# Decoder layer with routed experts: fp32 products in place of split operands, and a new order of a step's work

**Trace summary.** The page is one execution under the profiler, slowest core; times in us unless marked ns, Lnnn a source line. Parts: engine busy times, 40 slices in busy tenths (PEclk is TensorE's granted clock), DMA queues, the critical chain, the costliest instruction groups (busy, mean ns, idle before and its releaser), DMA issues.

```text
span 348.3 us, 7894 instructions
## 1 busy us (share of the span) xinstructions
PE 290.9 (84%) x2002; PEld 247.4 (71%) x2003; DVE 238.1 (68%) x871; ACT 182.4 (52%) x578; POOL 220.5 (63%) x415
## 2 busy tenths in 40 slices
PE   0877999998998989898988989898988869578970
PEld 0867788886777888887867778888876657466750
DVE  2426367886777777777877777778774776777770
ACT  3152656647473746456474737465554445466730
POOL 2426363766768585857768686868657317777772
PEclk9988899999999999999999999999999998999996
DMA  7805376515243251615243342516041053566630
GB/s 242 341 0 208 123 289 284 202 54 181 66 166 106 126 174 70 219 30 201 53 179 75 156 117 114 193 56 218 29 180 29 0 128 107 150 199 188 209 105 15
DMA packets 16150, 48.62 MB, mean 140 GB/s; under 512 B 2567, under 2 KB 10759, under 8 KB 13824
## 3 DMA queue, kind: packets, MB, share of 16 engines
q1 hardware_dynamic: 12480, 39.15, 33.7%
q0 software_dynamic: 3504, 8.96, 7.4%
q10 hardware_dynamic: 144, 0.26, 0.2%
HBM read 39.40 MB, written 9.38 MB: 140 GB/s over the span
## 4 chain that ended last, share of the span: by engine, by line
PE 27%; issue 21%; POOL 19%; DVE 16%; ACT 8%; DMA 4%; DVEq 2%; POOLq 1%; SPq 0%; ACTq 0%
PE bank L358 7%; PE bank L534 5%; POOL routed_rows L1169 5%; PE bank L380 4%; POOL rs L1134 3%; ACT h L633 3%; DVE st L777 3%; POOL rowx L1134 3%; PE bank L433 2%; DVE rowx L875 2%; DMA er_rows<-routed_rows 2%; POOL nmean L1132 2%; POOL ve L1131 2%; DVE ey L1010 2%; DVE zT_low L796 2%
## 5 line engine op out<-in xcount | busy, mean ns | idle before, releaser
L1131 POOL TENSOR_SCALAR ve<-mv 112x2 f32<-112x2 f32 x48 | 10.8, 226 | 59.6 <-DVE mv L785 58.4
L433 PE MATMUL bank<-cx,qt 128*112 128x375 f32 x128 | 47.2, 491 | 0.0
L450 PE MATMUL bank<-xpT,cx 128*128 128x112 f32 x384 | 45.5, 275 | 0.1
L1169 POOL DMA_INDIRECT routed_rows<-rowx,pos x32 | 32.4, 1012 | 20.3 <-POOL pos L1163 13.3
L450 PEld LDWEIGHTS bank<-xpT,cx 128*128 128x128 f32 x384 | 44.2, 192 | 0.4 <-DVE x L852 0.3
L633 ACT ACTIVATE h<-x,nm,rs 112x256 f32<-112x256 f32 x32 | 17.5, 593 | 48.1 <-POOL nm L1136 48.1
L1184 POOL DMA_INDIRECT out<-eo,eid x35 | 35.3, 1010 | 11.6 <-issue 8.7
L534 PE MATMUL bank<-wexp,ehT 128*128 x140 | 38.4, 399 | 1.9 <-ACT ehT L677 1.9
L380 PE MATMUL bank<-wval,h1T_sum 128*112 128x144 f32 x128 | 22.3, 300 | 20.7 <-DVE zT_low L796 18.8
L380 PEld LDWEIGHTS bank<-wval,h1T_sum 128*112 128x112 f32 x128 | 16.7, 178 | 23.9 <-DVE zT_low L796 22.0
L1199 POOL TENSOR_TENSOR h1T_sum<-h1T_high,h1T_low 128x448 f32<-128x448 f32 x16 | 18.4, 1152 | 16.9 <-DVE h1T_low L796 16.8
(11 more groups left out here) (166 smaller groups left out, 905.2 us busy)
## 6 DMA issues: line engine op xcount, KB each, us to landing
cx<-in_ctxs SPq DMA_DIRECT2D x16, 1518.0 KB, 6.4
er_rows<-routed_rows SPq DMA_DIRECT2D x35, 130.0 KB, 2.4
xs<-in_x SPq DMA_DIRECT2D x16, 224.0 KB, 2.9
wexp<-in_w_expert SPq DMA_DIRECT2D x1, 2048.0 KB, 8.0
routed_rows<-padt POOLq DMA_DIRECT2D x2, 520.0 KB, 4.5
bexp<-in_b_expert SPq DMA_DIRECT2D x1, 1024.0 KB, 10.8
wfold<-in_w_fold SPq DMA_DIRECT2D x1, 768.0 KB, 8.1
cst<-in_consts SPq DMA_DIRECT2D x1, 724.0 KB, 5.1
```

The lines of the kernel that those rows point to most:

```text
L433: m = pe.matmul(ps_xs[g], qt[:, c, g], cx[:, slot, g, NAT + c * S:NAT + (c + 1) * S], start=(c == 0), stop=(c == HALF - 1))
L450: m = pe.matmul(ps_z[c][:, g], cx[:, slot, g, n * D + c * P:n * D + (c + 1) * P], xpT[:, g, n], start=(n == 0), stop=(n == ST - 1))
L1169: pool.indirect_dma_start(out=scratch, out_offset=bass.IndirectOffsetOnAxis(ap=pos[:, slot, g:g + 1].bitcast(U32), axis=0), in_=row[:, slo ...
```

**Starting point.**

| what | value |
|---|---|
| median of 3 runs | 350.97 us (350.5 to 353.66) |
| profiled execution: own time, span | 350.26 us, 348.3 us |
| TensorE matmul (PE) busy | 290.9 us, 84% |
| TensorE weight load (PEld) busy | 247.4 us, 71% |
| VectorE (DVE) busy | 238.1 us, 68% |
| GpSimd (POOL) busy | 220.5 us, 63% |
| ScalarE (ACT) busy | 182.4 us, 52% |
| mean granted TensorE clock | 0.976 |

**Reference program.**

```python
x = x + self_attention(layernorm(x))        # 16 heads' q, k, v blocks; rotary; causal; softmax over width 256
x = x + cross_attention(ctx, ctx, layernorm(x))  # Wq, Wk, Wv, Wo with biases; 375 context rows
x = x + moe(layernorm(x))                   # 8 experts, top 1: out = (W[idx] x + b[idx]) * prob[idx]

# cross_attention
kp = k @ Wk.T;  vp = v @ Wv.T + bv;  qp = q @ Wq.T + bq
out = softmax(qp @ kp.T / 16) @ vp @ Wo.T + bo
```

**Change tried.** Every split operand becomes one fp32 tile and each triple of matmuls one fp32 matmul. VectorE's subtractions, GpSimd's addition h1T_sum and GpSimd's copy of the row numbers (posf to pos) are gone; VectorE writes the whole numbers itself. The orders of the engines within a step change: on TensorE the cross queries lead the step and the transposes of h1 move ahead of the first cross scores; on ScalarE the cross-query copies and h1T's copy come earlier, and the first half of zT is copied ahead of the norm for h2; on VectorE router_norm's means, deviation, router_bias and cross_min move; on GpSimd with_bias is done a step later, at the step's start.

```diff
-            def products(ps, pairs):
-                for n, (a, b) in enumerate(pairs):
-                    for i, (x, y) in enumerate(((0, 0), (0, 1), (1, 0))):
-                        m = pe.matmul(ps, a[x], b[y], ...)
             def first_product(p, n):
-                wait(pe, d_h1T, p + 1)
+                wait(pe, a_h1T, p + 1)
                 for c in range(HALF):
-                    m = products(ps[:, c], ...)
+                    m = pe.matmul(ps[:, c], wself[:, n, c], h1T[:, c].rearrange("p g t -> p (g t)"), start=True, stop=True)
             def first_v(p):
-                wait(pe, g_h1T, p + 1)
+                wait(pe, a_h1T, p + 1)
                 for g in range(G):
                     if g == 1:
-                        wait(pe, d_z, (p - 2) * HALF + 1)
+                        wait(pe, a_z, (p - 2) * HALF + 1)
             def cross_queries(p):
-                wait(pe, d_h2T, p + 1)
-                wait(pe, d_z, p * HALF)
+                wait(pe, a_h2T, p + 1)
+                wait(pe, a_z, p * HALF)
+                if live(p + 1):
+                    wait(pe, a_v, p + 2)
             def cross_out(p):
-                wait(pe, d_z, (p + 1) * HALF)
+                wait(pe, a_z, (p + 1) * HALF)
...
 # TensorE, step
+                cross_queries(s)
+                ranks(s - 2)
                 first_scores(s + 1)
-                ranks(s - 2)
-                cross_queries(s)
+                first_transposes(s + 2)
                 cross_scores(s, k, half, 0)
                 first_probs_T(s + 1)
-                first_transposes(s + 2)
                 cross_scores(s, k, half, 1)
...
 # ScalarE, step
                 norm(s + 2, 0, ...)                      # h1
+                qt of pair s
                 er of pair s - 2
-                qt of pair s
                 p1 of pair s + 1
+                evacuate(h1T, ...)
                 evacuate(p1T, ...)
-                evacuate(h1T[0], ...)
                 xp, xpT of pair s
+                evacuate(zT[:, 0], ps_z[0], ...)
                 norm(s + 1, 1, ...)                      # h2
-                evacuate(zT[0][:, c], ...) for both c
+                evacuate(zT[:, 1], ps_z[1], ...)
                 values(s + 2, k)
                 evacuate(h2T, ...)
...
 # VectorE, step
                 cross_residual(s - 1, ...)
+                router_norm(s - 1, ...)
+                norm_means(s - 1, 2)
+                deviation(s + 2, k)
                 first_min(s + 1)
-                router_norm(s - 1, ...)
                 route_rows(s - 2, k)
-                norm_means(s - 1, 2)
-                route_row(s - 2)
-                first_sum(s + 1)
-                deviation(s + 2, k)
+                router_bias(s - 1, ...)
+                route_row(s - 2, k)
                 cross_min(s, 0)
-                low_part(h1T ...)
                 cross_min(s, 1)
+                first_sum(s + 1)
                 first_residual(s + 1, ...)
                 cross_sum(s)
                 cross_norm(s + 1, ...)
                 norm_means(s + 1, 1)
                 rotate(s + 2)
-                first_norm(s + 3, ...)
-                low_part(zT ...)
-                router_bias(s - 1, ...)
-                norm_means(s + 3, 0)
                 router_max(s - 1)
                 route(s - 1)
-                low_part(h2T ...)
+                first_norm(s + 3, ...)
+                norm_means(s + 3, 0)
...
 # GpSimd, step
+                with_bias(s, k)
                 powers(s - 1, 2, 1 - k)
                 scatter(s - 2, k, ...)                   # its copy pos <- posf is gone
-                h1T_sum = h1T[0] + h1T[1]
                 powers(s + 1, 1, 1 - k)
                 rotated(s + 2)
                 powers(s + 3, 0, 1 - k)
-                with_bias(s + 1, 1 - k)
```

More of the change, by code:

```diff
@@ L8 @@
 F32 = mybir.dt.float32
-F32R = mybir.dt.float32r
 BF16 = mybir.dt.bfloat16
@@ L72, in sb @@
             return stack.enter_context(nc.sbuf_tensor(name, shape, dt))
-        def split(name, shape):
-            return [sb(f"{name}_{part}", shape, F32R) for part in ("high", "low")]
         def sem(name):
@@ L94, in build @@
         wself = sb("wself", [P, 2, HALF, P])
-        wqk_self = split("wqk_self", [P, 2, HALF, P])
         wval = sb("wval", [P, HALF, VX + P])
@@ L103, in build @@
         bfold = sb("bfold", [P, HALF + 2 * HALF * T + DX])
-        wqk = split("wqk", [P, HALF, D])
-        wvo = split("wvo", [P, HALF, DX])
+        wqk = sb("wqk", [P, HALF, D])
+        wvo = sb("wvo", [P, HALF, DX])
         bqk = sb("bqk", [P, HALF])
@@ L119, in build @@
         h1 = sb("h1", [T, G, D])
-        h1T = split("h1T", [P, HALF, G, T])
-        h1T_sum = sb("h1T_sum", [P, HALF, G, T])
+        h1T = sb("h1T", [P, HALF, G, T])
         tq = sb("tq", [P, 2, HALF, GT])
@@ L138, in build @@
         h2 = sb("h2", [T, G, D])
-        h2T = split("h2T", [P, HALF, G, T])
+        h2T = sb("h2T", [P, HALF, G, T])
         qt = sb("qt", [P, HALF, G, T])
@@ L142, in build @@
         xpT = sb("xpT", [P, G, ST, T])
-        zT = split("zT", [P, HALF, G, T])
+        zT = sb("zT", [P, HALF, G, T])
         mnx = sb("mnx", [T, G])
@@ L161, in build @@
         base = sb("base", [T, 2, E])
-        posf = sb("posf", [T, G])
         pos = sb("pos", [T, 2, G], I32)
@@ L247, in build @@
             "a_eh a_ehT").split())
[L249 to L252, removed]
+        (d_tq, d_tk, d_min1, d_ri1, d_x1, d_minx, d_rix, d_x2, d_lg, d_mxr, d_dif, d_w,
+         d_key, d_idx, d_oh, d_rk2, d_pos, d_base, d_bvo, d_row, d_tab, d_ey, d_eo, d_wrc, d_std) = (sem(n) for n in (
+            "d_tq d_tk d_min1 d_ri1 d_x1 d_minx d_rix d_x2 d_lg d_mxr d_dif d_w "
+            "d_key d_idx d_oh d_rk2 d_pos d_base d_bvo d_row d_tab d_ey d_eo d_wrc d_std").split())
         d_st = [sem(f"d_st{n}") for n in range(3)]
         d_mv = [sem(f"d_mv{n}") for n in range(3)]
-        g_const, g_h1T, g_q, g_k, g_x1b, g_id, g_pos = (
-            sem(n) for n in "g_const g_h1T g_q g_k g_x1b g_id g_pos".split())
+        g_const, g_q, g_k, g_x1b, g_id = (sem(n) for n in "g_const g_q g_k g_x1b g_id".split())
         d_gate, g_gate = sem("d_gate"), sem("g_gate")
@@ L351, in first_transposes @@
                 m.then_inc(pe_h1T, 1)
-            def products(ps, pairs):
-                for n, (a, b) in enumerate(pairs):
-                    for i, (x, y) in enumerate(((0, 0), (0, 1), (1, 0))):
-                        m = pe.matmul(ps, a[x], b[y], start=(n == 0 and i == 0), stop=(n == len(pairs) - 1 and i == 2))
-                return m
             def first_product(p, n):
                 ps, ready, used = ((ps_q, pe_q, d_tq), (ps_k, pe_k, d_tk))[n]
-                wait(pe, d_h1T, p + 1)
+                wait(pe, a_h1T, p + 1)
                 wait(pe, used, p)
                 for c in range(HALF):
-                    m = products(ps[:, c], [([w[:, n, c] for w in wqk_self],
-                                             [h[:, c].rearrange("p g t -> p (g t)") for h in h1T])])
+                    m = pe.matmul(ps[:, c], wself[:, n, c], h1T[:, c].rearrange("p g t -> p (g t)"), start=True, stop=True)
                 m.then_inc(ready, 1)
@@ L374, in first_v @@
                 wait(pe, d_x1, p)
-                wait(pe, g_h1T, p + 1)
+                wait(pe, a_h1T, p + 1)
                 for g in range(G):
                     if g == 1:
-                        wait(pe, d_z, (p - 2) * HALF + 1)
+                        wait(pe, a_z, (p - 2) * HALF + 1)
                     for c in range(HALF):
-                        m = pe.matmul(ps_v[g][:, c * P:c * P + VX], h1T_sum[:, c, g], wvx[:, c],
+                        m = pe.matmul(ps_v[g][:, c * P:c * P + VX], h1T[:, c, g], wvx[:, c],
                                       start=(c == 0), stop=(c == HALF - 1), skip_group_check=True)
@@ L409, in cross_transposes @@
                 if live(p + 1):
-                    wait(pe, d_h1T, p + 2)
+                    wait(pe, a_h1T, p + 2)
                 for c in range(HALF):
@@ L416, in cross_queries @@
             def cross_queries(p):
-                wait(pe, d_h2T, p + 1)
-                wait(pe, d_z, p * HALF)
+                wait(pe, a_h2T, p + 1)
+                wait(pe, a_z, p * HALF)
+                if live(p + 1):
+                    wait(pe, a_v, p + 2)
                 for c in range(HALF):
[L420 to L423, removed]
+                    for n in range(HALF):
+                        m = pe.matmul(ps_qt[c].rearrange("p g t -> p (g t)"), wqk[:, n, c * P:(c + 1) * P],
+                                      h2T[:, n].rearrange("p g t -> p (g t)"), start=(n == 0), stop=(n == HALF - 1))
+                    m.then_inc(pe_qt, 1)
             def cross_scores(p, slot, half, g):
@@ L454, in cross_out @@
             def cross_out(p):
-                wait(pe, d_z, (p + 1) * HALF)
+                wait(pe, a_z, (p + 1) * HALF)
                 for g in range(G):
```

(147 more changed lines are left out.)

**Forecast.** The prediction took TensorE to bound the steps: 1.42 us of wait saved, less 0.2 and 0.4, about 0.8 us times 16 steps, so 351 - 12 = 339 us, 8 times in 10 between 329 and 348.

**Outcome.** Faster: a run takes 3.8% less time than it did.

The changed kernel took 340.5 us (median of 4 runs, 336.55 to 342.73) against 352.14 us before; the ratio is 0.962, with a 95% interval of 0.953 to 0.970. The forecast was 339 us. The profiled execution of the changed kernel took 342.73 us, with a span of 340.9 us; it is the slowest of the four, with a granted clock of 0.82 between 12 and 40 us where the kernel before had 0.88, so steps are compared in stretches where both traces show a clock of 1.00.

A forecast was written before the change was run, and what follows sets the result against it.

The forecast's parts named there:

- The wait at the value product vanishes: TensorE, before the value product's second half: the 1.42 us wait per step goes, as only ScalarE's zT copy is awaited.
- TensorE bounds the steps, and its own work is the floor that is left: Every step: TensorE issues without a break in 15.9 us except for 1.42 us; its own work stays 14.5, at most 14.8.
- Fp32 costs TensorE nothing to 0.3 us per step: TensorE's products: eight query and key triples cost the same, four output triples between nothing and 0.06 us more each.
- A new wait of 0.3 to 0.5 us ahead of the cross queries, for h2T: TensorE, after the output product: cross queries wait 0.3 to 0.5 us per step for h2T, copied after six value copies.
- 0.8 us per step, 12 us in all: Net gain per step: 1.42 - 0.2 - 0.4, about 0.8 us, times 16 steps about 12 us; prologue and expert tail stay.
- The strongest way to slower, over 1.7 us per step of new waits: The h2T wait, or VectorE awaiting GpSimd's power in router_bias, costs over 1.7 us: 356 us; chance of over 1% slower 0.09.

**Why the size came out right and the bound did not.**

The main cause of the measured gain (352.1 to 340.5 us, ratio 0.962) is that a loop of dependences through four engines, which came back to the second half of the value product after 15.9 us, was opened. It ran from TensorE's value product, cross output and first scores over VectorE's residual, GpSimd's power, scatter of rows and addition, and ScalarE's norm for h2 (the normalized input of the cross attention) to the copy of zT and VectorE's subtraction from it. TensorE's wait of 1.42 us there vanished, and a step fell to 15.1 us. Two parts of the change each open it alone. With the split's work removed but every engine in its old order the kernel took 340.66 us, beside 349.86 us before; with the split kept and only the first half of zT copied ahead of the norm for h2 it took 340.22 us. How much of the gain belongs to which part can therefore not be told as a sum: either is nearly enough, since a step takes 15.1 to 15.3 us with one of them alone and 15.1 us with both.

Point by point:

- *The wait at the value product vanishes* (1.42 us per step): right. It is gone in the trace, and the distance over that product fell by 1.67 us, more than the recorded wait.
- *The step that failed: TensorE bounds the steps, and its own work is the floor that is left.* With 0.7 us per step of the cross queries left out of the kernel before, nothing got faster: in a step at full clock 1.80 us of waiting at the value product and 0.28 us ahead of the cross scores stood in place of 1.42 us, and the step stayed at 15.9 us. With the same work left out of the changed kernel a step stayed at 15.1 us, and the wait at the transposes of h1 (the normalized input of the self-attention) grew from between 0.2 and 0.3 us to about 1.0 us. TensorE was 84% and then 88% busy and in neither kernel was its own work the limit; the loops were, of 15.9 us before and, by the chain of waits, of 15.1 us through h1 after. In the changed kernel the margin is small: the trace records 1.44 us of idle time a step on TensorE before and 0.23 us after, which leaves 15.91 - 1.44 = 14.5 us and 15.09 - 0.23 = 14.9 us of its own work, where the forecast had at most 14.8. With the loop through h1 opened as well, by VectorE's first norm moved ahead of the router's maximum, a step took 15.04 us and the kernel 339.5 us, no faster by ratio. The Trainium skill (Perfetto Trace Analysis, Identifying the Most-Contended Engine) says to optimize the engine with the highest occupancy first, and to judge TensorE's headroom by MFU, its share of the peak rate, and by the busy share of its weight loads. Before the change TensorE led by its matmuls (84%) and by its weight loads (71%, VectorE 68%), and taking work from it gave nothing: these runs do not agree with the advice.
- *Fp32 costs TensorE nothing to 0.3 us per step*: right within a few hundredths. The output calls cost 0.24 us more per step, the cross queries 0.06, the q and k products 0.77 us each from start to start against 0.75; together 0.34 us. The Trainium skill (FP8 and Floating Point Precision, TensorE Precision Notes) counts four passes for true fp32; the trace fits it roughly: 0.378 us for an fp32 call of 224 columns against 0.11 us between the starts of two fp32r calls, a ratio of 3.4.
- *A new wait of 0.3 to 0.5 us ahead of the cross queries, for h2T*: the size was right, the place wrong. The cross queries did not wait in the steady steps. The stretch from the first scores to the transposes of h1 got 0.50 us longer, with 0.27 us of recorded wait: the transposes share PSUM bank 0 with the second half of the cross queries, whose copies stand on ScalarE behind the norm for h1. That norm waits for GpSimd's power, and the power waits for VectorE's first norm, which the new order puts behind the router's one-hot.
- *0.8 us per step, 12 us in all* (16 times 0.8 is 12.8; over the 15 intervals of a step it is 12): a step in mid-kernel lost 0.82 us. Over all 15 intervals between h2's transposes the profiled executions lost only (269.6 - 35.0)/15 - (260.9 - 34.2)/15 = 0.53 us each: before, the first two steps took 15.1 and 14.9 us and the last 13.5 us, and after, the first took 16.2 us, in part at the low clock. Of the 348.3 - 340.9 = 7.4 us between the two spans the steps gave 7.9 and the stretch ahead of them 0.8, and the tail took 1.3 back. The medians differ by 11.6 us; where the other 4 us come from is open.
- *That the size came out*: in part luck. The forecast took TensorE's own work plus one new wait for the step that is left. What is left is the next loop, which the forecast did not name, and it happens to stand 0.2 us above TensorE's own work.
- *The strongest way to slower, over 1.7 us per step of new waits*: did not come. What came was the place of a single copy: with zT copied behind the norm again, the changed kernel took 344.45 us, since a loop closed over another way in 15.5 us a step.

The Trainium skill (Perfetto Trace Analysis, Optimization Strategy) says that the same gap repeating on the engine that should be saturated can mean too few buffers in SBUF or PSUM. The trace before agrees in part: the second value product shares PSUM bank 5 with the first half of z, and its gap of 1.4 to 1.7 us came back in every step in mid-kernel. What ended it was an earlier copy or a shorter chain to the copy; another bank was not tried.

**What to carry to other kernels.**

A small idle time on the busiest engine, the same in every step, can be the visible end of a loop that holds the whole pipeline; follow the chain of waits once around to see whether it comes back to the same instruction after one period, and cut the loop where it is cheapest. In the kernel before, moving one copy gave as much as removing the split from every product. Then look for the next loop, and for the busiest engine's own work, before adding up gains: here they stood within some 0.5 us of each other, and the two ways of opening the first gained 3% each alone and 4% together.

**What the runs showed of the hardware.**

Less work on TensorE went with a lower clock here. With part of the cross queries left out of the kernel before, TensorE's granted clock fell from 1.00 to between 0.83 and 0.96 in several stretches of 10 to 15 us in mid-kernel (such a stretch mixes the two levels, 1.2 and 2.4 GHz), and the median rose to 357.2 us. What TensorE had done before was to idle 1.8 to 2.0 us in each step at the value product, in place of 1.4 to 1.7, and 0.2 to 0.3 us ahead of the cross scores. The same work left out of the changed kernel, where the idle time was 1.0 us, left the clock at 1.00 in mid-kernel. That the idle time is the cause was not tested.
